# Two attention layers and experts on one core: the stacking of the second attention's queries moved from VectorE to GpSimd

## What was changed

The function stack_q, which fills QSJ for half c of head J, goes from VectorE's program to GpSimd's, with the same four operations and the same waits. The stacks of head 0 were made by VectorE in unit 30 of the first attention; now GpSimd makes them behind its last sum of unit 31 and before it clears the second batch's keys. The other fourteen were made by VectorE between its maxima; now GpSimd makes them ahead of its masks, and two entries of the table that places them change.

```diff
--- before.py
+++ after.py
@@ -69,12 +69,12 @@
 LATER = {(0, 1): [("aot", 1, 0)], (0, 3): [("wo2", 1, 0)], (1, 1): [("aot", 1, 1)], (1, 3): [("wo2", 1, 1)],
          (3, 1): [("h4", 1, 0)], (3, 3): [("h4", 1, 1)], (4, 1): [("router", 1, 0)]}
 
-STACK = {(0, 0): (1, 0), (0, 4): (1, 1), (0, 8): (2, 0)}
+STACK = {(0, 0): (1, 0), (0, 3): (1, 1), (0, 8): (2, 0)}
 JOIN = {(0, 3): (0, 1), (0, 6): (1, 0), (0, 11): (1, 1)}
 for J in range(1, HEADS - 1):
     STACK[J, 1] = (J + 1, 1)
     if J + 2 < HEADS:
-        STACK[J, 6] = (J + 2, 0)
+        STACK[J, 8] = (J + 2, 0)
     JOIN[J, 3] = (J + 1, 0)
     JOIN[J, 11] = (J + 1, 1)
 
@@ -356,6 +356,19 @@
                 t = 2 * (n % 4)
                 pool.tensor_tensor(qkr[n // 4][:, t:t + 2, :], o4[:, n % 2], r4[:, n % 2], ALU.add).then_inc(s["qk"], 1)
 
+            def stack_q(J, c):
+
+                b, j = J // HPG, J % HPG
+                own = half_of(c)
+                qj = qkr[b][:, own, 0:128].rearrange("p t (g j d) -> p j t g d", g=NG, j=HPG)[:, j]
+                pool.wait_ge(s["qk"], 4 if b == 0 else 8)
+                if J:
+                    pool.wait_ge(s["tb"], 2 * J + c - 1)
+                link(pool.tensor_copy(QSJ[:, own, :, 0:8], qj))
+                pool.tensor_copy(QSJ[:, own, :, 16:24], qj)
+                pool.memset(QSJ[:, own, :, MROW:MROW + 1].bitcast(F32), 0.0)
+                pool.tensor_tensor(QSJ[:, own, :, 8:16], qj, QSJ[:, own, :, 0:8].bitcast(F32), ALU.subtract).then_inc(s["qsj"], 1)
+
             spread(1, NT)
             newton(1, NT, False)
 
@@ -395,6 +408,8 @@
                         pool.tensor_tensor(TS[:, U % 2, :], TS[:, U % 2, :], buf1(kt), ALU.add).then_inc(s["sum"], 1)
                     beside(U, kt)
 
+            stack_q(0, 0)
+            stack_q(0, 1)
             pool.wait_ge(s["main"], UNITS * STEPS)
             for x in KT[1]:
                 pool.memset(x.bitcast(F32), 0.0).then_inc(s["kz1"], 1)
@@ -402,6 +417,8 @@
                 for c in range(NC):
                     for kt in range(4 * c, 4 * c + 4):
                         pvi = 4 * c + kt
+                        if (J, pvi) in STACK:
+                            stack_q(*STACK[J, pvi])
                         off, _ = rows(c, kt)
                         for hh in range(2):
                             pool.wait_ge(s["exp2"], J * ST2 + 2 * pvi + hh + 1)
@@ -888,19 +905,6 @@
                     ins = dve.tensor_copy(KT[b][g][32 * g:32 * g + 32, own], src[32 * g:32 * g + 32, :])
                 ins.then_inc(s["kTd"], 1)
 
-            def stack_q(J, c):
-
-                b, j = J // HPG, J % HPG
-                own = half_of(c)
-                qj = qkr[b][:, own, 0:128].rearrange("p t (g j d) -> p j t g d", g=NG, j=HPG)[:, j]
-                dve.wait_ge(s["qk"], 4 if b == 0 else 8)
-                if J:
-                    dve.wait_ge(s["tb"], 2 * J + c - 1)
-                link(dve.tensor_copy(QSJ[:, own, :, 0:8], qj))
-                dve.tensor_copy(QSJ[:, own, :, 16:24], qj)
-                dve.memset(QSJ[:, own, :, MROW:MROW + 1].bitcast(F32), 0.0)
-                tt(QSJ[:, own, :, 8:16], qj, QSJ[:, own, :, 0:8].bitcast(F32), ALU.subtract).then_inc(s["qsj"], 1)
-
             def reduce_pieces(some):
                 for n, t, g, masked, k0, w in some:
                     dve.wait_ge(s["m2"], n + 1)
@@ -968,9 +972,6 @@
                         rotate(U // 4 - 3)
                     if k == 1 and U == last - 1:
                         stack_keys(0)
-                    if k == 7 and U == last - 1:
-                        stack_q(0, 0)
-                        stack_q(0, 1)
                     if k == 1 and U == last:
                         dve.wait_ge(s["main"], last * STEPS)
                         for i in (0, 4):
@@ -1061,8 +1062,6 @@
                     reduce_pieces(maxima_beside(J, step))
                     if (J, step) in JOIN:
                         stack_max(*JOIN[J, step])
-                    if (J, step) in STACK:
-                        stack_q(*STACK[J, step])
                     for kind, n, c in BESIDE.get((J, step), []):
                         beside(kind, n, c)
                     if (J, step) == (2, 5):
```

## What the kernel has to compute

```python
h = _rmsnorm(x, ln1_w)
qkv = jnp.einsum('bsh,oh->bso', h, wqkv)
q = qkv[..., :NH * HD].reshape(B, S, NH, HD)          # NH 16, HD 8, S 1024, B 2
k = qkv[..., NH * HD:(NH + NKV) * HD].reshape(B, S, NKV, HD)
q = _apply_rope(q, cos, sin)
k = _apply_rope(k, cos, sin)
scores = jnp.einsum('bqhd,bkhd->bhqk', q, jnp.repeat(k, 4, axis=2)) * HD ** (-0.5)
scores = jnp.where(causal[None, None], scores, jnp.finfo(scores.dtype).min)
probs = jax.nn.softmax(scores, axis=-1)
```

## Baseline

| engine | busy, us | share of the span | instructions |
|---|---|---|---|
| TensorE (PE), matrix products | 1194.4 | 93% | 6616 |
| VectorE (DVE) | 786.5 | 61% | 1580 |
| GpSimd (POOL) | 622.6 | 48% | 457 |
| ScalarE (ACT) | 600.8 | 47% | 874 |

### One profiled run, no edit

How to read it: one execution, slowest core, us unless ns; L and a number is a source line. 1 busy time by engine, 2 the same in 40 slices (tenths; PEclk the granted TensorE clock), 3 DMA queues, 4 the chain that set the end, 5 groups by cost and what they waited for, 6 DMA issues and landing times.

```text
span 1290.3 us, 18160 instructions
## 1 busy us (share of the span) xinstructions
PE 1194.4 (93%) x6616; PEld 640.9 (50%) x6616; DVE 786.5 (61%) x1580; ACT 600.8 (47%) x874; POOL 622.6 (48%) x457
## 2 busy tenths in 40 slices
PE   5899999999999999999999778888999988999897
PEld 3445444455445454444445344454555543665564
DVE  6666666566665566555765466677676670456445
ACT  2255654445554455544465224455556556432121
POOL 1488878678977789777889410221112112000000
PEclk8799999999999999999999779999999999999899
DMA  5000000000000000000000000000000000000000
GB/s 187 1 2 1 2 1 1 1 2 1 1 1 1 1 2 1 1 1 1 1 1 1 1 0 1 1 1 1 1 2 1 2 1 1 2 1 9 9 1 17
DMA packets 9336, 8.35 MB, mean 6 GB/s; under 512 B 3104, under 2 KB 8736, under 8 KB 8992
## 3 DMA queue, kind: packets, MB, share of 16 engines
q1 hardware_dynamic: 9248, 7.19, 1.8%
HBM read 6.01 MB, written 1.05 MB: 5 GB/s over the span
## 4 chain that ended last, share of the span: by engine, by line
PE 82%; DVE 8%; issue 5%; ACT 3%; POOL 2%; DMA 1%; SPq 0%; ACTq 0%; DVEq 0%; POOLq 0%
PE SC L1278 18%; PE PV L1289 17%; PE MX L1326 6%; PE MX L1252 6%; PE PV L1498 5%; PE SC L1554 4%; PE MX L1565 4%; PE SC L1555 4%; PE SC L1524 4%; DVE M L914 3%; PE XP L1168 2%; PE XP L1296 2%; PE XP L1235 2%; POOL TS L395 2%; DVE MC L836 2%
## 5 line engine op out<-in xcount | busy, mean ns | idle before, releaser
L395 POOL TENSOR_TENSOR TS<-TS,P 128x1024 f32<-128x1024 f32 x192 | 456.9, 2380 | 84.7 <-ACT P L505 63.8
L836 DVE TENSOR_REDUCE MC<-MX 128x2 f32<-128x1024 f32 x246 | 301.3, 1225 | 167.9 <-PE MX L1252 165.9
L505 ACT ACTIVATE P<-SC 128x1024 f32<-128x1024 f32 x256 | 249.2, 1023 | 204.1 <-PE SC L1278 202.1
L1289 PE MATMUL PV<-P,V 128*64 128x512 f32 x1024 | 246.4, 602 | 0.0
L1278 PE MATMUL SC<-QHL,KK 64*128 64x512 f32 x1024 | 165.9, 402 | 0.0
L911 DVE CUSTOM_DVE_ANT_0 TS<-MX,tri 128x128 f32<-128x128 f32 (+3 forms) x256 | 119.7, 486 | 34.7 <-PE MX L1326 32.7
L409 POOL TENSOR_SCALAR_AFFINE_SELECT P<-P 128x256 f32<-128x256 f32 x64 | 26.0, 407 | 226.0 <-ACT P L663 226.0
L914 DVE TENSOR_REDUCE M<-MX 128x1 f32<-128x512 f32 x128 | 88.4, 691 | 70.1 <-PE MX L1326 67.3
L663 ACT ACTIVATE P<-SC 128x1024 f32<-128x1024 f32 (+1 forms) x96 | 87.0, 955 | 83.8 <-PE SC L1524 83.8
L1289 PEld LDWEIGHTS PV<-P,V 128*64 128x64 f32 x1024 | 64.9, 136 | 118.3 <-issue 90.4
L1252 PE MATMUL MX<-KK,QHL 64*128 64x512 f32 x492 | 112.8, 454 | 4.4 <-DVE MC L836 3.5
(11 more groups left out here) (228 smaller groups left out, 1505.8 us busy)
## 6 DMA issues: line engine op xcount, KB each, us to landing
W13T<-in_L_ffn_w SPq DMA_DIRECT2D x1, 2048.0 KB, 8.9
X<-in_L_attn_x SPq DMA_DIRECT2D x2, 512.0 KB, 5.9
W2T<-in_L_ffn_w SPq DMA_DIRECT2D x1, 1024.0 KB, 10.0
MWB<-MR SPq DMA_DIRECT2D x64, 2.0 KB
out<-TS SPq DMA_DIRECT2D x4, 256.0 KB, 2.3
wqs<-in_L_attn_Wq SPq DMA_DIRECT2D x1, 512.0 KB, 4.1
wos<-in_L_attn_Wo SPq DMA_DIRECT2D x1, 512.0 KB, 6.1
AT<-in_L_wmod SPq DMA_DIRECT2D x1, 384.0 KB, 4.4
```

What stands on the lines that cost most here:

```text
L395: pool.tensor_tensor(TS[:, U % 2, :], TS[:, U % 2, :], buf1(kt), ALU.add).then_inc(s["sum"], 1)
L505: act.activation(buf1(kt), SCW[:, kt % 2, :], ACT.Exp, scale=DK ** -0.5).then_inc(s["exp"], 1)
L836: dve.tensor_reduce(MC[:, i % 2, :, i // 2], place(T, i), AX_X, ALU.max).then_inc(s["mred"], 1)
L1289: ins = mm(PV[64 * h:64 * h + 64, :], V1[b][:, kt, :], buf1(kt)[:, h * CH:(h + 1) * CH], start=(kt == 0), stop=(kt == NT - 1))
```

## A guess before measuring

The prediction took TensorE as busy about nine tenths in the second attention, with VectorE's maxima beside it, and the hand-over as hanging on GpSimd's last sums. 1287.5 + 4.3 - 1.8 = 1290.0 us, range 1283.5 to 1295.5.

## Timing with the edit

The edit hardly moved the run time (+0.24%).

The kernel after the change takes 1290.51 us (median of 13 runs, 1288.92 to 1292.06), against 1287.47 for the kernel before beside it. The ratio is 1.0024, with a 95% interval of 1.0017 to 1.0032: slower by 3.0 us.

The account below looks back on a forecast made before the run.

Parts of the forecast that it names:

- A loss of 4.3 us at the hand-over: Between the attentions: TensorE's turn waits for stacks behind GpSimd's last sum, delaying weighted values and denominators; 4.3 us lost.
- that risk: At the hand-over: TensorE may run slower after its longer wait, losing some 2 us more.
- A gain of 1.8 us, at most 4: Second attention: VectorE freed of 14 stackings, some 10 us of work; chain bounds the gain at about 4, 1.8 taken.
- bound of 4 us: Second attention: no stack-writing VectorE line reaches 1.2% of the 90 us chain; over 330 us, gain at most about 4.
- The strongest way to the other side: Second attention: VectorE's delay pushes every later maximum, so all 10 us come back against 4.3 lost; 1281.8 us.
- The sum: Whole kernel: 1287.5 us plus 4.3 lost at the hand-over less 1.8 gained from VectorE's stackings, 1290.0 us.

## Afterwards

### Why the prediction was right, and which terms were off

The main cause of the 3.0 us is the hand-over between the two attentions. TensorE turns the first stack of queries ahead of the last weighted values of unit 31, and after the change that stack is made behind GpSimd's last sum. TensorE waits 6.54 us with work behind the wait, which then runs at half pace. With head 0's two stacks alone moved to GpSimd the kernel took 1292.02 us against 1287.25, a ratio of 1.0038 (1.0024 to 1.0052); with the other fourteen alone moved it took 1287.76, a ratio of 0.9996 (0.9984 to 1.0008). With everything moved but the turn placed behind those weighted values it took 1288.00, so TensorE's order carried most of the loss. Stretches of the kernel before are told below from a second trace of it, since the first is of an execution of 1292.02 us and the second, of 1287.42, is near the median.

Point by point, as the prediction had it:

- *A loss of 4.3 us at the hand-over, since TensorE waits for the stack, then turns it, then weighs, then takes the denominators.* The mechanism was right, and it was mis-sized. The denominators ended 24.7 us after the start of the last unit's sums in place of 19.6, 5.1 us later where 3.75 were forecast; the first piece came 5.4 us later (27.02 against 21.60), the first exponential 6.1 us later (45.91 against 39.86), which is what stands against the 4.3. The prediction took TensorE's durations from products that ran without a wait before them: 1.94 us for the weighted values and 0.66 for the turn were 3.68 and 1.09 behind a wait of 6.5 us. It named that risk, at some 2 us, and left it out of the sum; the two terms came to 2.2 us more. The Trainium skill's page "TensorE: Matmul & The Clock Gate", section "What's actually happening", says that the array's clock is gated by how busy the engine has been; the trace agrees: the granted clock was 1.00 from 705 to 715 us, where TensorE was busy throughout, and 0.66 from 720 to 730, behind the wait. The kernel before went to half clock there too (0.53 from 720 to 730), behind a wait of 3.1 us for the last sum, but its weighted values had been done ahead of it.
- *Not in the prediction:* part of the loss comes back. From the first exponential of head 0 to its step 4 the kernel after took 30.1 us and the kernel before 32.6, at a granted clock of 0.89 against 0.79, and 1.83 of these 2.5 us lie in one output product (3.65 against 5.48). The kernel with only head 0's stacks moved shows the same 30.1 us, so the stackings in the maxima have no part in it. The share at half clock does not tell the length by itself: with the turn placed later, 1.3 us came back at a clock of 0.78, with the same product at 3.65, so it counts which products the half clock meets. That the later start is what moved it is read from the traces; no run set the clock apart.
- *A gain of 1.8 us, at most 4, from VectorE's stackings between the maxima.* The traces show 0.5 (41.90 to 41.34 us from step 4 of head 0 to head 1, and 41.36 with the fourteen alone moved), and next to nothing in heads 1 to 7: there VectorE was busy 7.6 us less, and the two pieces in which the eleven stackings of these heads lie took 66.44 and 171.36 us in place of 66.46 and 171.39. The freed time turned into waiting: in 160 us of heads 2 to 6 VectorE sat idle 13.6 us in place of 10.3 ahead of its masked maxima, for TensorE's pieces, while TensorE's idle time ahead of them stayed at 6.1 against 6.2. The times alone do not settle the size: the fourteen moved alone cost 0.5 us by the medians, with an interval from a gain of 2.1 to a loss of 1.0, and moved on top of head 0's two they took off 1.5 (1292.02 to 1290.51, ratios 1.0038 and 1.0024 with intervals that overlap). The prediction had the right evidence, the chain of waits, but its bound of 4 us scaled the smallest share shown for one line, 1.2% of 90 us, to the whole stage, while the stack has four lines. Followed by the stack's own instructions, the chain of the kernel before holds 0.5 us of them, all in two stackings of head 0, and none in heads 1 to 7.
- *The strongest way to the other side, that all 10 us of VectorE's stackings come back,* is refuted by the fourteen moved alone: that interval ends at 0.9984, a gain of 2.1 us.
- *The sum.* Forecast: 4.3 - 1.8 = 2.5. Shown by the trace of after beside the second trace of the kernel before: 6.05 at the hand-over, less 2.53 up to step 4 of head 0, less 0.56 by the stackings, is 2.96; the other stretches differ by 0.2 in all, and the medians by 3.0. The place and the sign of the loss were foreseen. That the size came out within 0.5 us is luck: a hand-over taken as too cheap, a return that was not foreseen and a gain taken as too large nearly cancelled.

GpSimd was no worse a place for the fourteen: its stack of 1.17 us against VectorE's 0.8 came in time, since heads 1 to 7 took no longer. The Trainium skill's "GPSIMD Engine Reference", section 4.1, "Engine selection", puts GpSimd at about half VectorE's speed on operations with two inputs and near it on those with one; here, on 128 elements, the subtraction took 456 ns against 274 and a copy 291 against 222, so 1.7 and 1.3 times as long: closer than half speed on the one, and not quite level on the other.

### What to carry to other kernels

Before work is moved to an engine with room, look where its queue stands when the first consumer asks: a share of 48% said nothing of the 15 us of back-to-back sums ahead of the first stack, and one wait in the program order of the busiest engine holds all that stands behind it. If the wait can't go, put it behind the work that doesn't need it; here that was worth some 2 of 3.0 us. Time freed on an engine counts only where the busiest engine waits for it in the chain, and a wait of TensorE is priced with the products behind it at half clock, and with what the clock does some tens of us later.

### What the runs showed of the hardware

Two executions of the same kernel differ in where TensorE runs at half clock: the two traces of the kernel before took 77.8 and 74.5 us for head 0, and the first four steps ran 1.3 us apart. The granted clock was 0.70 and 0.79 in these steps. The first pair of traces would have credited the change with 6.4 us in head 0, where the second trace of before shows 3.1.

VectorE's first copy of head 0's stack, made while GpSimd was summing, ended only with that sum. In the second trace of the kernel before:

```profile
689.65 5.10 POOL L395 TENSOR_TENSOR TS<-TS,P 128x1024 f32<-128x1024 f32 x2
...
692.97 1.87 DVE L899 CAST QSJ<-qkr 128x128 fp32r<-128x128 f32 x1
...
695.25 0.21 DVE L899 CAST QSJ<-qkr 128x128 fp32r<-128x128 f32 x1
```

The copy that takes 0.21 us the second time took 1.87 and ended at 694.84, as GpSimd's sum ended at 694.75; in the first trace it took 1.93. The Trainium skill's "GPSIMD Engine Reference", section 1, "Specifications", says that GpSimd shares its interfaces to SBUF with VectorE and contends with it in a two-port mode of VectorE's, or when VectorE reads two inputs from SBUF; whether that is the cause was not tried. It cost the kernel before nothing that shows, since these stacks were needed 20 us later.
